# One chain of row statistics for two sets of rows in the first layer of a graph network

**Profile.** One profiled execution on the slowest core, in us unless ns is written; L12 is line 12 of the kernel. 1 busy time (PEld: TensorE's weight loads), 2 busy tenths in 40 slices (PEclk: granted clock), 3 DMA queues, 4 the chain that ended last, 5 costly groups with the idle time before them and its releaser, 6 DMA issues. The chain is left out here.

```text
span 3419.3 us, 83639 instructions
## 1 busy us (share of the span) xinstructions
PE 2860.0 (84%) x17489; PEld 1817.2 (53%) x17489; DVE 2970.1 (87%) x11499; ACT 2127.1 (62%) x4701; POOL 2446.3 (72%) x2888
## 2 busy tenths in 40 slices
PE   1355538888888888888884999999999999999998
PEld 0122226666666666666662555555555555555554
DVE  8866649998899899899985999999999999999998
ACT  0000028888888888888882666666666666666665
POOL 1477747777777777777764877777777777777774
PEclk9855669999999999999996999999999999999999
DMA  0000025555455455555543666665665666666664
GB/s 21 13 1 1 1 66 163 163 162 162 153 160 164 150 163 159 154 163 160 164 148 88 171 169 165 164 170 163 163 171 163 165 169 164 164 169 163 164 169 121
DMA packets 551500, 472.79 MB, mean 138 GB/s; under 512 B 255762, under 2 KB 524833, under 8 KB 551176
## 3 DMA queue, kind: packets, MB, share of 16 engines
q1 hardware_dynamic: 493128, 365.94, 37.2%
q0 software_dynamic: 58048, 103.50, 11.1%
HBM read 313.07 MB, written 156.06 MB: 137 GB/s over the span
## 5 line engine op out<-in xcount | busy, mean ns | idle before, releaser
L2610 POOL DMA_INDIRECT s_rows<-h_dram,s_idx x1044 | 994.1, 952 | 293.8 <-issue 256.6
L2730 PE MATMUL sp_g<-s_wb,s_hT 128*128 128x512 f16 x2349 | 609.3, 380 | 0.0
L2213 POOL DMA_INDIRECT m_xg<-in_x_dram,m_lst x522 | 509.0, 975 | 136.4 <-issue 64.4
L2743 PE MATMUL sp_g<-s_proj,s_onehot 128*128 128x384 f16 x3132 | 594.3, 326 | 0.0
L2743 PEld LDWEIGHTS sp_g<-s_proj,s_onehot 128*128 128x128 f16 x3132 | 306.0, 98 | 172.2
L2229 POOL TENSOR_TENSOR m_q_rows<-m_x1s,m_h1s 128x384 f32<-128x384 f32 x261 | 261.1, 1000 | 170.4 <-ACT m_h1s L2278 151.9
L2718 PE MATMUL sp_p<-s_wq,s_dT 128*128 128x384 f16 x1566 | 344.5, 329 | 44.7 <-DVE s_proj L2853 19.5
L2657 ACT ACTIVATE s_ru<-sp_g,s_unscale 128x768 f32<-128x768 f32 x261 | 235.0, 900 | 190.1 <-PE sp_g L2743 190.1
L2250 ACT ACTIVATE m_h<-m_x,m_nm,m_rs 128x128 f32<-128x128 f32 x783 | 325.8, 478 | 0.5 <-DVE m_nm L2384 0.5
L2278 ACT ACTIVATE m_h1s<-m_x1s,m_nm,m_rs 128x128 f32<-128x128 f32 x783 | 325.5, 478 | 0.0
L2244 ACT ACT_TABLE_LOAD x1 | 1.3, 1283 | 480.8 <-DVE m_mv L2374 480.8
(11 more groups left out here) (291 smaller groups left out, 7119.5 us busy)
## 6 DMA issues: line engine op xcount, KB each, us to landing
m_x<-in_x_dram SPq DMA_DIRECT2D x261, 192.0 KB
h_dram<-m_h1s SPq DMA_DIRECT2D x261, 192.0 KB
q_dram<-m_q_rows SPq DMA_DIRECT2D x261, 192.0 KB
s_h_rows<-h_dram SPq DMA_DIRECT2D x261, 192.0 KB
s_q_rows<-q_dram SPq DMA_DIRECT2D x261, 192.0 KB
out_dram<-s_out_rows SPq DMA_DIRECT2D x261, 192.0 KB
s_erow<-lists_src SPq DMA_DIRECT2D x261, 128.0 KB
m_reset<-resets SPq DMA_DIRECT2D x261, 64.0 KB
```

The lines of the kernel that those rows point to most:

```text
L2213: G_.indirect_dma_start(out=xg[:, st.slot(4), q, :], out_offset=None, in_=x[:, :], in_offset=bass.IndirectOffsetOnAxis(ap=lst[:, st.slot(U ...
L2610: G_.indirect_dma_start(out=rows[:, s4, q, :], out_offset=None, in_=h1_dram[0:G * GROUP, :], in_offset=bass.IndirectOffsetOnAxis(ap=idx[:, ...
L2730: T.matmul(bank[:, t, :], hT[:, st.slot(4), of, t * P:(t + 1) * P], wb[:, w, :], start=(q == 0), stop=False, skip_group_check=True)
L2743: mm = T.matmul(ps_g[s2][:, t, 0:H3], onehot[:, st.slot(4), k, t * P:(t + 1) * P], proj[:, s2, k, w, :], start=False, stop=(k == 1 and w = ...
```

**Starting point.**

| what | value |
|---|---|
| time, median of 3 runs | 3422.96 us (3420.8 to 3424.43) |
| the profiled execution's own time | 3421.11 us |
| its span | 3419.3 us |
| busy in the span: PE, DVE, ACT, POOL | 84%, 87%, 62%, 72% |
| busy between 1000 and 1500 us, inside the first layer: PE, DVE, ACT, POOL | 436.11, 442.41, 430.38, 378.62 us |
| granted TensorE clock there | 0.99 |

**Task.**

```python
def _layernorm(x, axis=-1, eps=1e-05):
    m = jnp.mean(x, axis=axis, keepdims=True)
    v = jnp.var(x, axis=axis, keepdims=True)
    return (x - m) / jnp.sqrt(v + eps)
...
    h = jnp.maximum(_layernorm(x, axis=-1), 0.0)
    x = x + _L0_gnn_ref(h, edge_index, L0_gnn_W1, L0_gnn_b1, L0_gnn_W2, L0_gnn_b2)
    h = jnp.maximum(_layernorm(x, axis=-1), 0.0)
    x = x + _L1_gnn_ref(h, src, dst, L1_gnn_W_in, ...)
...
    # first layer: messages of both ends of an edge, maximum by destination
    x_col = x[col]
    feat = jnp.concatenate([x_col, x[row] - x_col], axis=-1)
    h = jax.nn.relu(feat @ W1 + b1)
    messages = h @ W2 + b2
    out = jax.ops.segment_max(messages, col, num_segments=x.shape[0])
```

**Modification.** The three columns of the second set are put beside the five of the first: statistics, aggregated values, roots, reciprocals and shifts of a turn have eight columns. The new rows of a group go with the loaded rows of the group five turns later. The second set's own aggregation stage, root, reciprocal and shift are gone; the eight aggregations stand in one stage, then one root, one reciprocal and one shift over eight columns. The stages of the joint chain run five turns more at the end. In VectorE's list the statistics of the loaded rows now come ahead of the running maximum.

```diff
--- before.py
+++ after.py
@@ -85,20 +85,21 @@
 def fixed_loop(eng, total, stages, span=UN):
 
 
+    stages = [(at[0], at[1], at[2] if len(at) > 2 else 0) for at in stages]
     turns = (total - PEEL * UN) // span
     rest = total - PEEL * UN - turns * span
     for n in range(PEEL * UN):
-        for lag, stage in stages:
+        for lag, stage, _ in stages:
             if n >= lag:
                 stage(Step(0, n - lag, span))
     if turns > 0:
         with eng.Fori(0, turns) as i:
             for n in range(PEEL * UN, PEEL * UN + span):
-                for lag, stage in stages:
+                for lag, stage, _ in stages:
                     stage(Step(i, n - lag, span))
-    for n in range(rest + max(lag for lag, _ in stages)):
-        for lag, stage in stages:
-            if n - lag < rest:
+    for n in range(rest + max(lag + more for lag, _, more in stages)):
+        for lag, stage, more in stages:
+            if n - lag < rest + more:
                 stage(Step(turns, PEEL * UN + n - lag, span))
 
 
@@ -2084,6 +2085,8 @@
     ident_f, other_i, in_lists, resets = (env[k] for k in ("ident_f", "other_i", "in_lists", "resets"))
     SPAN = 7 * UN
     WIDTH = 5 * P
+    NEXT = 5
+    COLUMNS = 5 + TILES
 
     with ExitStack() as ctx:
         def sb(name, shape, dt=F32):
@@ -2109,11 +2112,11 @@
         reset = sb("reset", [P, UN, P])
         x3 = sb("x3", [P, UN, TILES, D])
         xg = sb("xg", [P, 4, 2, D])
-        stats = sb("stats", [P, 2, 5, 6])
-        mv = sb("mv", [P, 2, 5, 2])
-        std = sb("std", [P, 2, 5])
-        rs = sb("rs", [P, 4, 5])
-        nm = sb("nm", [P, 4, 5])
+        stats = sb("stats", [P, 2, COLUMNS, 6])
+        mv = sb("mv", [P, 2, COLUMNS, 2])
+        std = sb("std", [P, 2, COLUMNS])
+        rs = sb("rs", [P, 4, COLUMNS])
+        nm = sb("nm", [P, 4, COLUMNS])
         h = sb("h", [P, 2, 5, D])
         hT = sb("hT", [P, 2, WIDTH])
         hid = sb("hid", [P, 4, WIDTH])
@@ -2122,11 +2125,6 @@
         gain_rows = sb("gain_rows", [P, 2, D])
         onehot = sb("onehot", [P, 2, GROUP])
         x1s = sb("x1s", [P, 4, GROUP])
-        stats1 = sb("stats1", [P, 2, 3, 6])
-        mv1 = sb("mv1", [P, 2, 3, 2])
-        std1 = sb("std1", [P, 2, 3])
-        rs1 = sb("rs1", [P, 2, 3])
-        nm1 = sb("nm1", [P, 2, 3])
         h1s = sb("h1s", [P, 4, GROUP])
         q_rows = sb("q_rows", [P, 4, GROUP])
 
@@ -2135,7 +2133,7 @@
         ps_m, ps_g, ps_x = (ps(q) for q in ("m", "g", "x"))
 
         names = ("weights const prep bn mv std rs h hg tn hT hidep hide msge scan gain scT gT oh "
-                 "xp x1 bn1 mv1 std1 rs1 h1 q go").split()
+                 "xp x1 bn1 h1 q go").split()
         like = dict(xp="ext", gT="hi", q="O")
         S = {q: env["named"](f"a_{like.get(q, q)}") for q in names}
         d_lst, d_x, d_gat = ([env["named"](f"a_{q}{k}") for k in range(4)] for q in ("ent_in", "x_in", "gathered"))
@@ -2152,6 +2150,9 @@
 
             if st.past(back):
                 eng.wait_ge(sems[st.slot(len(sems), back)], st.landed(len(sems), back, per))
+
+        def is_group(st, back=0):
+            return not st.peeled or 0 <= st.t - back < G
 
         @block.sync
         def _(sp):
@@ -2239,7 +2240,7 @@
                 act.wait_ge(S["const"], 3)
 
                 def deviation(st):
-                    after(act, "mv", st, per=5)
+                    after(act, "mv", st, per=COLUMNS)
                     after(act, "rs", st, per=2, back=2)
                     A.activation(std[:, st.slot(2), :], mv[:, st.slot(2), :, 1], ACT.Sqrt, bias=eps[:, :]).then_inc(S["std"], 1)
 
@@ -2265,20 +2266,15 @@
                     after(act, "xp", st, back=2)
                     A.activation(gain_rows[:, st.slot(2), :], ps_g[:, 0:D], ACT.Relu).then_inc(S["gT"], 1)
 
-                def deviation1(st):
-                    after(act, "mv1", st, per=3)
-                    after(act, "rs1", st, per=2, back=2)
-                    A.activation(std1[:, st.slot(2), :], mv1[:, st.slot(2), :, 1], ACT.Sqrt, bias=eps[:, :]).then_inc(S["std1"], 1)
-
                 def normalize1(st):
-                    after(act, "rs1", st, per=2)
+                    after(act, "rs", st, per=2, back=-NEXT)
                     after(act, "q", st, back=4)
                     landed(act, d_h1, st, back=4)
                     for q in range(3):
                         A.activation(h1s[:, st.slot(4), q * D:(q + 1) * D], x1s[:, st.slot(4), q * D:(q + 1) * D], ACT.Relu,
-                                     bias=nm1[:, st.slot(2), q:q + 1], scale=rs1[:, st.slot(2), q:q + 1]).then_inc(S["h1"], 1)
-
-                fixed_loop(act, G, [(4, deviation), (7, gains_turned), (6, hidden), (5, columns), (8, deviation1), (4, normalize),
+                                     bias=nm[:, st.slot(4, -NEXT), 5 + q:6 + q], scale=rs[:, st.slot(4, -NEXT), 5 + q:6 + q]).then_inc(S["h1"], 1)
+
+                fixed_loop(act, G, [(4, deviation, NEXT), (7, gains_turned), (6, hidden), (5, columns), (4, normalize),
                                     (9, normalize1)], SPAN)
 
         @block.tensor
@@ -2288,7 +2284,7 @@
             with pe.If(other < 1):
                 pe.wait_ge(S["weights"], 5 * 16)
                 pe.wait_ge(S["const"], 3)
-                pe.wait_ge(S["prep"], 7 + 3 * TILES)
+                pe.wait_ge(S["prep"], 8 + 3 * TILES)
 
                 def turn_rows(st):
                     after(pe, "h", st, per=3)
@@ -2353,6 +2349,7 @@
                 link(V.tensor_copy(b2_part[:, 1, :], b2_rest[:, 0, :]))
                 link(V.tensor_tensor(b2_rest[:, 1, :], b2_rest[:, 0, :], b2_part[:, 1, :], ALU.subtract))
                 link(V.tensor_copy(b2_part[:, 2, :], b2_rest[:, 1, :]))
+                link(V.memset(stats[:, :, :, :], 1.0))
                 for q in range(3):
                     for t in range(TILES):
                         link(V.tensor_copy(b2_wide[32 * q:32 * q + 1, t, :], b2_part[32 * q:32 * q + 1, q, :]))
@@ -2361,22 +2358,29 @@
                     s2 = st.slot(2)
                     landed(v, d_x, st)
                     landed(v, d_gat, st, per=32)
-                    after(v, "mv", st, per=5, back=2)
+                    after(v, "mv", st, per=COLUMNS, back=2)
                     for q in range(5):
                         rows = x3[:, st.slot(UN), q, :] if q < 3 else xg[:, st.slot(4), q - 3, :]
                         V.bn_stats(stats[:, s2, q, :], rows).then_inc(S["bn"], 1)
 
                 def averages(st):
-                    after(v, "bn", st, per=5)
+                    if is_group(st):
+                        after(v, "bn", st, per=5)
+                    if is_group(st, NEXT):
+                        after(v, "bn1", st, per=3, back=NEXT)
                     after(v, "std", st, back=2)
                     v.sem_inc(S["go"], 1)
-                    for q in range(5):
+                    for q in range(COLUMNS):
                         V.bn_aggr(mv[:, st.slot(2), q, :], stats[:, st.slot(2), q, :]).then_inc(S["mv"], 1)
 
                 def scales(st):
                     after(v, "std", st)
-                    after(v, "h", st, per=3, back=4)
-                    after(v, "hg", st, per=2, back=4)
+                    if is_group(st, 4):
+                        after(v, "h", st, per=3, back=4)
+                        v.sem_inc(S["go"], 1)
+                        after(v, "hg", st, per=2, back=4)
+                    if is_group(st, 4 + NEXT):
+                        after(v, "h1", st, per=3, back=4 + NEXT)
                     V.reciprocal(rs[:, st.slot(4), :], std[:, st.slot(2), :]).then_inc(S["rs"], 1)
 
                 def shifts(st):
@@ -2410,29 +2414,12 @@
 
                 def statistics1(st):
                     after(v, "x1", st)
-                    after(v, "mv1", st, per=3, back=2)
+                    after(v, "mv", st, per=COLUMNS, back=2 - NEXT)
                     for q in range(3):
-                        V.bn_stats(stats1[:, st.slot(2), q, :], x1s[:, st.slot(4), q * D:(q + 1) * D]).then_inc(S["bn1"], 1)
-
-                def averages1(st):
-                    after(v, "bn1", st, per=3)
-                    after(v, "std1", st, back=2)
-                    v.sem_inc(S["go"], 1)
-                    for q in range(3):
-                        V.bn_aggr(mv1[:, st.slot(2), q, :], stats1[:, st.slot(2), q, :]).then_inc(S["mv1"], 1)
-
-                def scales1(st):
-                    after(v, "std1", st)
-                    after(v, "h1", st, per=3, back=2)
-                    V.reciprocal(rs1[:, st.slot(2), :], std1[:, st.slot(2), :]).then_inc(S["rs1"], 1)
-
-                def shifts1(st):
-                    v.wait_ge(S["rs1"], st.count(2) - 1)
-                    V.scalar_tensor_tensor(out=nm1[:, st.slot(2), :], in0=mv1[:, st.slot(2), :, 0], scalar=-1.0, in1=rs1[:, st.slot(2), :],
-                                           op0=ALU.mult, op1=ALU.mult).then_inc(S["rs1"], 1)
-
```

(6 more changed lines are left out.)

**Effect.** The kernel now needs 3.9% less time.

The changed kernel takes 3291.2 us (3290.9 to 3292.27) against 3422.54 us, medians of 4 runs each, a ratio of 0.9614 with an interval of 0.9602 to 0.9626. The profiled execution's span is 3290.3 us against 3419.3 us.

The account below looks back on a forecast made before the run. VectorE's own list was taken to set the 4.83 us turn; about 0.55 us saved, less 0.19 us wait and 0.03 us for wider columns, nets 0.33 us, 86 us over 261 turns: 3337 us, range 3300 to 3392 us.

Parts of the forecast that it names:

- VectorE's own sequence sets the turn: First layer: VectorE's instructions, end to end with short gaps, alone fix the 4.83 us turn; TensorE has slack.
- 0.33 us a turn: Net saving on VectorE's list: about 0.55 us taken out, about 0.19 and 0.03 us given back; turn about 4.50 us.
- ScalarE loses a root too, which keeps it out of the way: First layer, ScalarE: one root fewer keeps this engine from limiting the turn; no size given.
- The joint cost of the moved statistics: VectorE, between running maximum and gains: with the statistics no longer between them, a new wait of about 0.19 us.
- counter-case: Late maximum and gains join TensorE, ScalarE, VectorE in one round trip: about 3449 us; slower by over 0.2%: chance 0.09.
- The 4.36 us given for TensorE: TensorE's need per turn, gains' transposition to last product; just below 4.50 us, so nearly all the saving reaches the end.

**Why the direction was right and the size was not.**

**The main cause.** The kernel before was held by three sequences at once, with nearly no free time in any: VectorE's own list; a round trip through ScalarE and GpSimd (second root, two normalizations, GpSimd's addition, first shift, statistics and aggregations of x1, second root; 4.83 us in the turn that was read); and one between TensorE and VectorE (transposition of the gains, results, messages, running maximum, five statistics, gains). The change shortens all three. The one root over eight columns stands at the head of ScalarE's turn, so that it no longer stops in the middle of its turn, ahead of the normalizations; the moved statistics free the path from the running maximum to the gains; and VectorE loses a reciprocal and a shift. Neither half works alone. The changed kernel takes 3291.2 us; with the running maximum alone put back ahead of the statistics it took 3445.1 us, and the kernel before with only that order changed took 3443.5 us, both slower than the 3422.5 us of before. With the order changed and the second reciprocal and shift left out the kernel took 3412.3 us; with the second root left out too, 3289.1 us. So the removal of the root, once the order is right and VectorE has room, is worth 123 us.

**"VectorE's own sequence sets the turn" was the step that failed.** VectorE was busy 442.41 of 500 us in the first layer, more than any other engine, and its list is nearly gapless in the timeline, so the prediction took it for the only limit and let 0.33 us a turn saved there reach the end. It shared the place. With the second reciprocal and shift left out of the kernel before, 0.36 us of VectorE work a turn, the time was 3420.1 us, a ratio of 0.9994 with an interval of 0.9984 to 1.0003: the first shift grew from 0.318 to 0.501 us, and VectorE waited 0.17 us a turn more for TensorE's messages. The Trainium skill, page Perfetto Trace Analysis, section Identifying the Most-Contended Engine, advises optimizing the engine of the highest occupancy first; that run shows where this stops helping, as the fullest engine got shorter and nothing came of it. That the direction was right is in part luck: the savings on VectorE count only because the same change also cut the other two sequences, which the prediction did not see.

**"ScalarE loses a root too, which keeps it out of the way" had it backwards.** The root was no spectator. Before, ScalarE stopped for 79.6 us in 1000 us (192 times) for the second aggregations in the middle of its turn, made the root, then 2.4 us of normalizations in a row (1202.11 to 1204.52 us). Only then could GpSimd add the normalized rows (1204.60 to 1205.60 us), and the first shift, begun at 1205.31 us, ended with that addition at 1205.63 us; the statistics of x1, the second aggregations and the next second root follow it. Now ScalarE stops once, ahead of its only root, and the normalizations follow without another stop. It does not stop for less time, 85.7 us in 1000 us; the place of the stop has changed. GpSimd's addition then lies earlier against the shift, which ends with it in 49 of 266 turns instead of 220 of 261. That the circle closes through the addition is read from the traces; no run moved the addition alone.

**The joint cost of the moved statistics was mis-sized and its gain missed.** With the statistics moved ahead, the gains stand right behind the running maximum. The prediction gave back 0.19 us for a wait there, by the wait of the second aggregations on their statistics. It measured 0.03 us (8.9 us over 259 turns). What the move brings was not seen: five statistics stood between the maximum and the gains, in a circle with TensorE. With the old order in the changed kernel that circle takes 5.15 us in the turn read (1203.43 to 1208.58 us; 4.97 us in most), and VectorE waits 0.79 us in it; with the new one, 4.32 us (1203.22 to 1207.54 us). The forecast's own counter-case, a new circle of gains, transposition, results, messages and maximum, described the circle that was already there and was about to go.

**Why the old order costs more than before.** In the changed kernel with the old order, the gains' way back through ScalarE stands behind the joint root, which waits for eight aggregations. From the start of the transposition to the results took 0.96 us before (1204.18 to 1205.14 us) and 1.17 us there (1203.43 to 1204.60 us). This fits the longer circle, but no run tested it alone. For the new order alone, at 3443.5 us, the cause stays open. Its second root still stands in ScalarE's turn, and its second shift went from 0.187 to 0.289 us on average: in 105 of 261 turns, against 20 before, it takes over 0.3 us while GpSimd issues its gather. But its first shift went from 0.318 to 0.227 us, so the two nearly cancel.

**The size.** The sum was 0.33 us a turn; the mean turn fell from 4.97 to 4.47 us, 0.50 us. Three terms were too small: the gains' wait was 0.16 us less than allowed for; the idle time ahead of the second reciprocal and shift, 0.11 us (18.8 and 8.3 us over 240 turns), goes with them and was left out of the sum; and the first shift, put at no change, went from 0.315 us over five columns to 0.207 us over eight, as it mostly begins at the end of GpSimd's addition or after it. Against that the joint reciprocal, which now waits for more semaphores, has 0.22 us of idle time before it (56.8 us over 261) where the first had 0.09 us (21.1 us over 240); the one-hot rows (0.434 instead of 0.390 us) and the wait ahead of the joint aggregations cost 0.04 us more each. Together that comes to 0.50 us. The 4.36 us given for TensorE, from the start of its first product to the end of its last, was no floor. Read in the same way, the changed kernel's TensorE takes 4.49 us (1203.22 to 1207.71 us) in a turn of 4.32 us, as the next transposition begins at 1207.54 us, 0.17 us before the recorded end of the last product; and 0.21 us of that is a wait for GpSimd's rows.

**What sets the turn now.** With a reciprocal and a shift of no use put on VectorE in the changed kernel, the time went up by 67 us to 3358.1 us. They take 0.38 us of VectorE and cost 0.26 us of the turn. So there VectorE's list is the main limit: the prediction's premise became true, for the greater part, only after the change.

**What to carry to other kernels.**

In a software pipeline with several engines nearly full, trace each cross-engine circle through one turn, from an instruction to its next turn, before trusting the fullest engine. A circle in which each step begins when the one before it ends is as binding as a full list, and shortening one of two shows nothing. Count in it the instructions that another engine holds up, such as the shift here. An instruction of 0.3 us that makes an engine stop in mid turn can be worth more than its own time, as here 123 us over 261 turns. When a merge and a change of order come in one edit, test both halves: here either half alone made the kernel slower.

**What the hardware showed that was not expected.**

- The shift, a VectorE instruction with two inputs in SBUF, stands still while GpSimd adds rows in SBUF. In the kernel before it took 0.70 us when begun at 1200.09 us, in an addition of GpSimd from 1199.77 to 1200.77 us; in the changed kernel with the old order, where it was clear of that addition in nearly all turns, its mean was 0.167 us. With GpSimd over it in most turns (second reciprocal and shift left out, new order) its mean was 0.536 us. In the changed kernel, a shift begun 0.09 us before the addition ended took no longer than 0.17 us, so a slight overlap did not show. A shift begun late in GpSimd's issue of a gather stood still as well: with only the order changed, one begun at 1604.06 us, 0.35 us into an issue from 1603.71 to 1604.65 us, took 0.48 us. The Trainium skill, page SBUF — State Buffer, section SBUF: two separate sides, says that of a VectorE instruction with two SBUF inputs and a GpSimd instruction that reads SBUF, the one that starts first keeps the shared ports and the other blocks until it is done; the ends at 1200.79 and 1200.77 us agree with that.
- A wait on VectorE's own earlier instruction cost 0.03 us behind the running maximum (8.9 us over 259 turns of the changed kernel) and 0.18 to 0.19 us behind the statistics (37.3 us in 198 times before, 39.4 us in 218 times with the second root left out). The two are not to be used for one another.
- Merging the two chains cost a wait: the joint reciprocal has 0.22 us of idle time before it instead of 0.09 us, booked mostly as issue, 50.0 of 56.8 us. It now stands behind waits on the root, both normalizations and GpSimd's rows. The Trainium skill, page Perfetto Trace Analysis, section Identifying Dependency Chains, notes that an instruction waiting on several engines may get extra wait instructions in front of it; that fits, but no run here took these waits away.
